# A vision-transformer block on one core: the convolution's normalised tokens laid out channel by channel

## The chip, the cores and the metric

The kernel runs on one core of a Trainium2 chip. The metric is the device time of one launch in microseconds, the median of three runs.

## The reference

128 images are cut into 196 patches of 16x16x3 and projected to 192 channels; with the class token each image has 197 tokens. Then comes a long convolution over the tokens (one filter for each channel) on layer-normalised tokens with a residual, and a mixture of four experts on layer-normalised tokens with a residual. Only the convolution matters here.

```python
h = concatenate([cls_tok, patches @ W_proj.T + b_proj], axis=1)      # (128, 197, 192)
n = _layernorm(h)                                                   # over the 192 channels
k = _implicit_filter(197, ...)                                      # (197, 192)
h = h + fft_conv(n, k) + n * bias                                   # causal, each channel by itself
h = h + experts(_layernorm(h))
```

## The kernel before

The tokens stay in SBUF as `H`, with the 128 images on the partitions. Stage A projects the patches, stage B convolves, stage C runs the experts; they follow one another. Stage B works through the 192 channels in 48 groups of four. For each group POOL multiplies the tokens by the reciprocal deviation and writes them in reversed order to `u`; TensorE transposes `u` (it is the stationary operand, the identity moves) in eight steps into PSUM; ScalarE copies the result to fp16, VectorE forms the fp16 remainder; TensorE then multiplies both with a skewed copy of the filter (24 matmuls), and VectorE adds the result to `H`. `u`, both transposed tiles and the result have two slots each. TensorE's order is turn(g+2), convolve(g), turn(g+3), convolve(g+1); turn(g+2) waits until VectorE has read the transposed tiles of group g, and VectorE's order is add(g), then the remainders of group g+2.

Of the kernel before, what the change touches and what calls it, by code (L numbers as in the profile page):

```python
# [6 lines left out]
P = 128  # L7
# [11 lines left out]
L = 1 + G * G  # L19
# [14 lines left out]
CG = 4  # L34
NCG = D // CG
L1 = L - P
# [505 lines left out]
def stage_b(nc, sem, sb, H, ident, kpad):  # L542

    with ExitStack() as st:
        v1 = sb(st, "v1", [P, L])
        rs = sb(st, "rs", [P, L])
        t1 = sb(st, "t1", [P, L])
        u = sb(st, "u", [P, 2, L, CG])
        uT0 = sb(st, "uT0", [P, 2, 2, CG * P], F16)
        uT1 = sb(st, "uT1", [L1, 2, 2, CG * P], F16)  # L550
        skew = sb(st, "skew", [P, SKEW_SLOTS, CG, L, 2], F16)
        tp0 = st.enter_context(nc.psum_tensor("tp0b", [P, 2, 512], F32))
        tp1 = st.enter_context(nc.psum_tensor("tp1b", [L1, 2, 512], F32))
        yps = st.enter_context(nc.psum_tensor("yps", [P, 2, CG, 256], F32))
        skew_in = [sem(f"skew_in{i}") for i in range(SKEW_SLOTS)]
        ln1, ln1_sqrt, normed, turned, highs, lows, conv, added = (
            sem(s) for s in ("ln1", "ln1_sqrt", "b_normed", "b_turned", "b_highs", "b_lows", "b_conv", "b_added"))
        block = st.enter_context(nc.Block())

        def skew_dma(sp, g, s):  # L560

            src = kpad[bass.ds(CG * g, CG), 0:L, :]
            src = bass.AP(src.tensor, src.offset, [[2, P], [2 * PADDED, CG], [1, 2 * L]])
            sp.dma_start(skew[:, s, :, :, :].rearrange("p c t h -> p c (t h)"), src).then_inc(skew_in[s], 16)

        @block.sync
        def _(sp):
            for s in range(SKEW_SLOTS):
                skew_dma(sp, s, s)
            with sp.Fori(1, NCG // SKEW_SLOTS) as it:  # L570
                for s in range(SKEW_SLOTS):
                    g = it * SKEW_SLOTS + s
                    sp.wait_ge(conv, g - SKEW_SLOTS + 1)
                    skew_dma(sp, g, s)

        @block.vector
        def _(dve):
            n = [0]

            def step(ins):  # L580
                ins.then_inc(ln1, 1)
                n[0] += 1
                dve.wait_ge(ln1, n[0])

            step(dve.tensor_scalar(v1[:, :], H[:, :, STAT0], 1.0 / D, EPS, ALU.mult, ALU.add))
            dve.wait_ge(ln1_sqrt, 1)
            step(dve.reciprocal(rs[:, :], t1[:, :]))
            step(dve.tensor_tensor(t1[:, :], rs[:, :], rs[:, :], ALU.mult))
            step(dve.tensor_tensor(t1[:, :], t1[:, :], v1[:, :], ALU.mult))
            step(dve.tensor_scalar(t1[:, :], t1[:, :], -0.5, 1.5, ALU.mult, ALU.add))  # L590
            step(dve.tensor_tensor(rs[:, :], rs[:, :], t1[:, :], ALU.mult))

            def low_parts(g, s):

                dve.wait_ge(highs, 2 * g + 1)
                wait(dve, conv, g - 1)
                dve.tensor_tensor(uT0[:, s, 1, :], tp0[:, s, :], uT0[:, s, 0, :], ALU.subtract).then_inc(lows, 1)
                dve.wait_ge(highs, 2 * g + 2)
                dve.tensor_tensor(uT1[:, s, 1, :], tp1[:, s, :], uT1[:, s, 0, :], ALU.subtract).then_inc(lows, 1)

            def add(g, s):
                dve.wait_ge(conv, g + 1)
                h = H[:, :, bass.ds(CG * g, CG)]
                dve.scalar_tensor_tensor(h, yps[:, s, :, 0:L].rearrange("p c t -> p t c"), 1 / KSCALE, h, ALU.mult,
                                         ALU.add).then_inc(added, 1)

            low_parts(0, 0)
            low_parts(1, 1)
            add(0, 0)
            low_parts(2, 0)  # L610
            add(1, 1)
            low_parts(3, 1)
            with dve.Fori(1, NCG // 2 - 1) as it:
                for s in range(2):
                    add(2 * it + s, s)
                    low_parts(2 * it + s + 2, s)
            for s in range(2):
                add(NCG - 2 + s, s)
            dve.wait_ge(added, NCG)

        @block.gpsimd
        def _(pool):
            pool.wait_ge(ln1, 6)

            def normalise(g, s):
                wait(pool, turned, g - 1)
                pool.tensor_tensor(u[:, s, ::-1, :], H[:, :, bass.ds(CG * g, CG)],  # L627
                                   rs[:, :].rearrange("p (t o) -> p t o", o=1).to_broadcast([P, L, CG]),
                                   ALU.mult).then_inc(normed, 1)

            normalise(0, 0)
            normalise(1, 1)
            with pool.Fori(1, NCG // 2) as it:
                for s in range(2):
                    normalise(2 * it + s, s)

        @block.scalar
        def _(act):
            act.wait_ge(ln1, 1)
            act.activation(t1[:, :], v1[:, :], ACT.Sqrt).then_inc(ln1_sqrt, 1)  # L640

            def high_parts(g, s):
                act.wait_ge(turned, g + 1)
                wait(act, conv, g - 1)
                act.activation(uT0[:, s, 0, :], tp0[:, s, :], ACT.Copy).then_inc(highs, 1)
                act.activation(uT1[:, s, 0, :], tp1[:, s, :], ACT.Copy).then_inc(highs, 1)

            high_parts(0, 0)
            high_parts(1, 1)
            with act.Fori(1, NCG // 2) as it:  # L650
                for s in range(2):
                    high_parts(2 * it + s, s)

        @block.tensor
        def _(pe):
            def turn(g, s):

                pe.wait_ge(normed, g + 1)
                wait(pe, lows, 2 * (g - 1))
                for c in range(CG):  # L660
                    pe.transpose(tp0[:, s, c * P:(c + 1) * P], u[:, s, L1:L, c], ident[:, :])
                for c in range(CG):
                    mm = pe.transpose(tp1[:, s, c * P:(c + 1) * P], u[:, s, 0:L1, c], ident[:, :])  # L663
                mm.then_inc(turned, 1)

            def convolve(g, s, slot, uses):
                pe.wait_ge(lows, 2 * g + 2)
                pe.wait_ge(skew_in[slot], 16 * uses)
                wait(pe, added, g - 1)
                for c in range(CG):  # L670
                    o = yps[:, s, c, :]
                    t = slice(c * P, (c + 1) * P)
                    for n, (part, h) in enumerate(((0, 0), (0, 1), (1, 0))):
                        pe.matmul(o[:, 0:L], uT0[:, s, part, t], skew[:, slot, c, :, h], start=(c % 2 == 0 and n == 0),
                                  stop=False, skip_group_check=True)
                    for part, h in ((0, 0), (0, 1), (1, 0)):
                        mm = pe.matmul(o[:, P:L], uT1[:, s, part, t], skew[0:L1, slot, c, P - L1:P, h], start=False,
                                       stop=True, skip_group_check=True)
                mm.then_inc(conv, 1)

            turn(0, 0)
            turn(1, 1)

            for s in range(SKEW_SLOTS):
                turn(s + 2, s % 2)
                convolve(s, s % 2, s, 1)
            with pe.Fori(1, NCG // SKEW_SLOTS - 1) as it:
                for s in range(SKEW_SLOTS):
                    g = it * SKEW_SLOTS + s
                    turn(g + 2, s % 2)  # L690
                    convolve(g, s % 2, s, it + 1)
            for s in range(SKEW_SLOTS):
                g = NCG - SKEW_SLOTS + s
                if g + 2 < NCG:
                    turn(g + 2, s % 2)
                convolve(g, s % 2, s, NCG // SKEW_SLOTS)
# [34 lines left out]
def wait(eng, sem, value):  # L731

    if isinstance(value, int) and value <= 0:
        return
    eng.wait_ge(sem, value)
# [844 lines left out]
```

## Time and profile before

| what | value |
|---|---|
| time, median of 3 (lowest to highest) | 1458.04 us (1457.85 to 1458.14) |
| time of the profiled execution | 1457.11 us |
| its span | 1455.1 us |
| PE busy | 1329.0 us (91%) |
| DVE busy | 1157.1 us (80%) |
| ACT busy | 842.8 us (58%) |
| POOL busy | 607.0 us (42%) |
| stage B, first normalise to last add | starts at 465.3 us and 593.6 us |

PE, DVE, ACT and POOL are TensorE, VectorE, ScalarE and GpSimd; PEld is the load of TensorE's stationary operand, which overlaps PE. The span is what the profiler saw from the first instruction to the last.

### The profile page before, as it was taken

Reading aid. Unit: us, or ns where it says so; the run is one execution under the profiler, and the core shown is the slowest. Engines: PE = TensorE matmul, PEld = TensorE weight load, DVE = VectorE, ACT = ScalarE, POOL = GpSimd, SP = SyncE. Lnnn points to the kernel's source line nnn. Section 1 sums busy time; section 2 is a strip of 40 time slices with the busy share of each in tenths; the row PEclk is TensorE's granted clock in tenths of the full one; section 3 lists DMA queues with packets and bytes.
Section 4 is the critical chain, followed back from the end, with each engine's and each line's share of the span. In section 5 each row is a group of like instructions: output and inputs, shape, how many; then the busy total and the mean of one; then the engine's idle time right before and its main releaser. Section 6 shows DMA issues by size and latency. Waiting matters only on the chain. (4 is left out here: it accounts for less than half of the span.)

```text
span 1455.1 us, 45668 instructions
## 1 busy us (share of the span) xinstructions
PE 1329.0 (91%) x14582; PEld 1267.8 (87%) x14582; DVE 1157.1 (80%) x2517; ACT 842.8 (58%) x1589; POOL 607.0 (42%) x659
## 2 busy tenths in 40 slices
PE   6999999999996999445499999999999999999996
PEld 5989999999996999335499999899998999999995
DVE  4788676766766888799889998998887888888884
ACT  3667555555553444256477776566665666666662
POOL 1122111211212666137477772377776333333333
PEclk9999999999998999655599999999999999999998
DMA  9755744555441555302323321233333221221120
GB/s 306 261 183 196 303 152 152 206 210 189 151 152 46 146 161 159 126 9 81 135 93 104 105 95 57 62 104 109 106 110 98 62 62 58 60 62 59 58 62 17
DMA packets 79359, 177.09 MB, mean 122 GB/s; under 512 B 11564, under 2 KB 60190, under 8 KB 78574
## 3 DMA queue, kind: packets, MB, share of 16 engines
q1 hardware_dynamic: 54786, 123.78, 25.8%
q0 software_dynamic: 19648, 40.12, 8.0%
q10 hardware_dynamic: 4780, 11.20, 2.3%
q8 instruction: 98, 1.61, 0.5%
q14 instruction: 47, 0.39, 0.1%
HBM read 129.46 MB, written 46.28 MB: 121 GB/s over the span
## 5 line engine op out<-in xcount | busy, mean ns | idle before, releaser
L1398 PE MATMUL cps<-H,w1s 128*128 128x256 f16 x3060 | 435.5, 274 | 2.5 <-DVE H L1141 2.5
L1414 PE MATMUL cps<-w2s,H 128*128 x3672 | 402.5, 246 | 4.2 <-DVE H L1141 4.2
L1289 ACT ACTIVATE H<-cps,b1s 128x256 f32<-128x256 f32 x612 | 288.1, 471 | 201.0 <-PE cps L1398 186.4
L1509 POOL DMA_INDIRECT out<-H x204 | 218.1, 1069 | 293.2 <-issue 292.5
L1414 PEld LDWEIGHTS cps<-w2s,H 128*128 128x128 f16 x3672 | 321.0, 98 | 19.9 <-issue 5.9
L1398 PEld LDWEIGHTS cps<-H,w1s 128*128 x3060 | 290.1, 98 | 26.5 <-issue 3.1
L314 PE MATMUL acc<-wp,xh 128*128 128x193 f16 x1176 | 291.6, 248 | 7.7 <-DVE xl L432 3.8
L316 PE MATMUL acc<-wp,xh 128*128 128x193 f16 x1176 | 292.1, 248 | 0.0
L317 PE MATMUL acc<-wp,xl 128*128 128x193 f16 x1176 | 291.4, 248 | 0.0
L432 DVE TENSOR_TENSOR xl<-tp,xh 128x896 f16<-128x896 f32 x168 | 183.0, 1089 | 119.1 <-ACT xh L228 118.7
L228 ACT ACTIVATE xh<-tp 128x896 f16<-128x896 f32 x168 | 154.0, 916 | 183.4 <-PE tp L297 178.7
L869 POOL DMA_INDIRECT rows<-H,dest x197 | 201.2, 1021 | 88.9 <-issue 59.1
L523 POOL COPY H<-xr 128x384 f32<-128x384 f32 x168 | 89.0, 530 | 350.8 <-PE tp L297 335.1
L1150 DVE TENSOR_TENSOR H<-H 128x512 f16<-128x512 f32 x306 | 212.3, 694 | 10.5
L1148 DVE CAST H<-H 128x512 f16<-128x512 f32 x306 | 132.1, 432 | 86.4 <-ACT H L1289 78.2
L314 PEld LDWEIGHTS acc<-wp,xh 128*128 128x128 f16 x1176 | 114.9, 98 | 15.4 <-issue 5.5
L297 PE MATMUL tp<-ident,H 128*128 128x128 f32 x840 | 121.6, 276 | 6.8 <-ACT H L235 6.8
L316 PEld LDWEIGHTS acc<-wp,xh 128*128 128x128 f16 x1176 | 114.7, 98 | 1.7
L317 PEld LDWEIGHTS acc<-wp,xl 128*128 128x128 f16 x1176 | 115.5, 98 | 0.1
L1276 ACT ACTIVATE H<-H 128x192 f32<-128x192 f32 x204 | 99.3, 536 | 12.3 <-DMA H<-rows 12.3
L297 PEld LDWEIGHTS tp<-ident,H 128*128 128x128 f32 x840 | 97.0, 143 | 6.8 <-issue 6.8
L627 POOL TENSOR_TENSOR u<-H,rs 128x788 f32<-128x788 f32 x48 | 76.7, 1598 | 59.9 <-PE tp1b L663 42.5
(193 smaller groups left out, 1873.4 us busy)
## 6 DMA issues: line engine op xcount, KB each, us to landing
xr<-x SPq DMA_DIRECT2D x84, 896.0 KB, 4.5
H<-rows SPq DMA_DIRECT2D x102, 196.0 KB
skew<-kpad SPq DMA_DIRECT2D x48, 394.0 KB, 3.4
wsplit<-H ACTq DMA_DIRECT2D x1, 5376.0 KB, 15.1
out<-H POOLq DMA_INDIRECT x204
rows<-H,dest POOLq DMA_INDIRECT x197, 2.4
w1s<-wsplit SPq DMA_DIRECT2D x2, 1536.0 KB, 9.6
H<-w ACTq DMA_DIRECT2D x1, 2304.0 KB, 40.4
```

Source lines behind the costliest of these rows:

```text
L228: act.activation(xh[:, n % 2, :], tp[n % 2][:, 0:HT], ACT.Copy).then_inc(high, 1)
L297: mm = pe.transpose(tp[n % 2][:, i * P:(i + 1) * P], piece[:, i % 4 * P:i % 4 * P + P], ident[:, :])
L314: pe.matmul(o, xh[:, s, t], wp[:, 0, k, :], start=(k == 0 and i % 2 == 0), stop=False, skip_group_check=True)
L316: pe.matmul(o, xh[:, s, t], wp[:, 1, k, :], start=False, stop=False, skip_group_check=True)
L317: mm = pe.matmul(o, xl[:, s, t], wp[:, 0, k, :], start=False, stop=(k == KC - 1), skip_group_check=True)
L432: dve.tensor_tensor(xl[:, n % 2, :], tp[n % 2][:, 0:HT], xh[:, n % 2, :], ALU.subtract).then_inc(low, 1)
L869: pool.indirect_dma_start(out=rows, out_offset=bass.IndirectOffsetOnAxis(ap=place, axis=0), in_=source, in_offset=None, bounds_check=E * R ...
L1150: dve.tensor_tensor(gl[:, s, b:b + 2, :], gel[:, b:b + 2, :], gh[:, s, b:b + 2, :], ALU.subtract).then_inc(gs_done, 1)
L1289: act.activation(gel[:, b, :], ps[:, b % 3, 0:TS], ACT.Gelu, bias=b1s[:, bass.ds(NB * ex + b, 1)], scale=1 / WSCALE).then_inc(gel_done, 1)
L1398: mm = pe.matmul(o, w1s[:, h, bass.ds(ex * HID + part * W1F + b * P, P)], mov, start=(n == 0), stop=(n == 4))
L1414: mm = pe.matmul(o, g[:, s, b, t], w2s[:, h, bass.ds(ex * (NB * D) + b * D, D)], start=(b == 0 and j == 0 and n == 0), stop=(b == NB - 1 a ...
L1509: pool.indirect_dma_start(out=out_rows, out_offset=bass.IndirectOffsetOnAxis(ap=zi[:, slot, j:j + 1], axis=0), in_=z[:, slot, j, 0:D], in_ ...
```

## The change

`u` is stored as [slot, channel, token] in place of [slot, token, channel]. POOL reads and computes in the same order (token outside, channel inside) but writes successive channels 788 bytes apart; each transpose reads the tokens of its channel side by side, where it read every fourth element before.

```diff
-        u = sb(st, "u", [P, 2, L, CG])
+        u = sb(st, "u", [P, 2, CG, L])
...
             def normalise(g, s):
                 wait(pool, turned, g - 1)
-                pool.tensor_tensor(u[:, s, ::-1, :], H[:, :, bass.ds(CG * g, CG)],
+                pool.tensor_tensor(u[:, s, :, ::-1].rearrange("p c t -> p t c"), H[:, :, bass.ds(CG * g, CG)],
                                    rs[:, :].rearrange("p (t o) -> p t o", o=1).to_broadcast([P, L, CG]),
                                    ALU.mult).then_inc(normed, 1)
...
                 for c in range(CG):
-                    pe.transpose(tp0[:, s, c * P:(c + 1) * P], u[:, s, L1:L, c], ident[:, :])
+                    pe.transpose(tp0[:, s, c * P:(c + 1) * P], u[:, s, c, L1:L], ident[:, :])
                 for c in range(CG):
-                    mm = pe.transpose(tp1[:, s, c * P:(c + 1) * P], u[:, s, 0:L1, c], ident[:, :])
+                    mm = pe.transpose(tp1[:, s, c * P:(c + 1) * P], u[:, s, c, 0:L1], ident[:, :])
                 mm.then_inc(turned, 1)
```

## Rows read from the trace of the kernel before

**Rows 1.** Timeline of stage B: start us, duration us, engine, line, operation, count.
```profile
540.74 0.73 PE L661 MATMUL tp0b<-ident,u 128*128 128x128 f32 x4
...
541.05 0.98 DVE L604 SCALAR_TENSOR_TENSOR H<-yps,H 128x788 f32 x1 [0.38 <-PE yps L677]
...
541.80 0.43 PE L674 MATMUL yps<-skew,uT 128*128 128x197 f16 x3
...
542.54 0.68 DVE L599 TENSOR_TENSOR uT<-tp1b,uT 69x512 f16<-69x512 f32 x1
...
543.29 0.73 PE L661 MATMUL tp0b<-ident,u 128*128 128x128 f32 x4
```

**Rows 2.** Timeline of stage A, seven transposes of contiguous data and the matmul behind them.
```profile
332.24 0.92 PE L297 MATMUL tp<-ident,H 128*128 128x128 f32 x7
333.00 0.25 PE L314 MATMUL acc<-wp,xh 128*128 128x193 f16 x1
```

**Rows 3.** Page, part 5: POOL's group of the normalisation.
```profile
L627 POOL TENSOR_TENSOR u<-H,rs 128x788 f32<-128x788 f32 x48 | 76.7, 1598 | 59.9 <-PE tp1b L663 42.5
```

## The prediction

> In stage B TensorE runs without a gap: one group takes 543.29 - 540.74 = 2.55 us, of which the eight transposes hold it 541.80 - 540.74 = 1.06 us, or 0.13 us each [rows 1]. In stage A a transpose of contiguous data of the same shape costs (333.00 - 332.24) / 7 = 0.11 us [rows 2]. So the new layout should take about 0.19 us from each group's turn.
>
> TensorE is not alone at its limit, though. VectorE's add starts at 541.05 and its second remainder ends at 542.54 + 0.68 = 543.22, only 0.07 us before the turn that waits for it [rows 1]. With two slots, a loop over two groups holds one turn and convolution on TensorE and one add with two remainders on VectorE, one after the other; both it and TensorE's own work now give about 2.55 us a group. Taking 0.19 us from the turn shortens the loop by half of that, so I expect a group to take about 2.46 us, with VectorE's wait turning up in front of the turns. Over some 46 groups this is 0.09 x 46 = 4.1 us. If the first load hides less than I count, it is nearer 3 us; if VectorE's chain gives way, up to 0.19 x 46 = 8.7 us.
>
> POOL's work is off the path: 1.6 us of each 2.55 us, idle for the rest [rows 1, 3]. Its step of 788 bytes between writes may make it slower; up to half as long again, 2.4 us, still fits.
>
> The strongest way to the other side is that POOL's scattered writes double its instruction to 3.2 us [rows 3], so that POOL sets the pace and the kernel ends about 0.7 x 46 = 32 us later, near 1490 us.
>
> I predict 1453.9 us, with a range of 1449.5 to 1457.6 us; chances 0.62 for faster by over 0.2%, 0.25 for within 0.2%, 0.13 for slower.

## The result, and the profile after

The kernel takes 1453.4 us (median of 11 runs, 1451.34 to 1455.76) where the kernel before, timed alongside, takes 1457.67 us (median of 11, 1454.37 to 1459.12). The ratio is 0.9978 with a 95% interval of 0.9971 to 0.9986: faster by 0.22%, or 0.0022 x 1457.67 = 3.2 us (2.0 to 4.2 us by the interval). The two medians lie further apart, 4.3 us; the means of the same runs, 1456.82 and 1453.56 us, lie 3.3 us apart.

The trace of the changed kernel, by the tile `u` (engine, operation, count; duration min/median/max in ns; first and last start in us):

```profile
L661 PEld LDWEIGHTS tp0b<-ident,u x192: 137/141/230, 466.2 to 583.0; 128*128 128x128 f32 x192
L661 PE MATMUL tp0b<-ident,u x192: 272/273/474, 466.2 to 583.1; 128*128 128x128 f32 x192
L663 PEld LDWEIGHTS tp1b<-ident,u x192: 141/141/241, 466.9 to 583.5; 128*69 128x69 f32 x192
L627 POOL TENSOR_TENSOR u<-H,rs x48: 1588/1607/1612, 464.6 to 579.0; 128x788 f32<-128x788 f32 x48
```

The same view of the kernel before:

```profile
L661 PEld LDWEIGHTS tp0b<-ident,u x192: 195/212/226, 467.0 to 587.1; 128*128 128x128 f32 x192
L663 PEld LDWEIGHTS tp1b<-ident,u x192: 201/222/237, 467.7 to 587.6; 128*69 128x69 f32 x192
```

A load of the stationary operand falls from 212 and 222 ns to 141 ns. A turn does not save eight times that difference, which would be 0.6 us, as loads overlap one another. Before the change the eight loads of a turn take 0.56 and 0.59 us for four each:

```profile
543.27 0.56 PEld L661 LDWEIGHTS tp0b<-ident,u 128*128 128x128 f32 x4
...
543.74 0.59 PEld L663 LDWEIGHTS tp1b<-ident,u 128*69 128x69 f32 x4
```

After it they take 0.42 and 0.47 us, as the timeline below shows. POOL's instruction goes from a mean of 1598 ns [rows 3] to 1606 ns: the scattered write costs nothing worth naming.

The timeline of the changed kernel in the middle of stage B, which answers to [rows 1] (start us, duration us, engine, line, operation, count):

```profile
539.89 0.68 DVE L599 TENSOR_TENSOR uT<-tp1b,uT 69x512 f16<-69x512 f32 x1
...
540.29 0.22 PEld L677 LDWEIGHTS yps<-skew,uT 69*128 69x128 f16 x3
...
540.62 0.42 PEld L661 LDWEIGHTS tp0b<-ident,u 128*128 128x128 f32 x4
...
542.27 0.68 DVE L599 TENSOR_TENSOR uT<-tp1b,uT 69x512 f16<-69x512 f32 x1
...
542.86 0.22 PEld L677 LDWEIGHTS yps<-skew,uT 69*128 69x128 f16 x3
...
543.02 0.42 PEld L661 LDWEIGHTS tp0b<-ident,u 128*128 128x128 f32 x4
543.05 0.62 PE L661 MATMUL tp0b<-ident,u 128*128 128x128 f32 x4
...
543.40 0.47 PEld L663 LDWEIGHTS tp1b<-ident,u 128*69 128x69 f32 x4
...
543.95 0.43 PE L674 MATMUL yps<-skew,uT 128*128 128x197 f16 x3
...
545.58 0.42 PEld L661 LDWEIGHTS tp0b<-ident,u 128*128 128x128 f32 x4
```

The turn at 543.05 takes 543.95 - 543.05 = 0.90 us instead of 1.06. But the two turns start differently. VectorE's last remainder ahead of the turn at 540.62 ends at 539.89 + 0.68 = 540.57, while the last loads of the convolution ended at 540.29 + 0.22 = 540.51: TensorE's loader stands idle for 0.11 us and goes on 0.05 us after VectorE. The turn at 543.02 finds VectorE done at 542.95 and follows the convolution's loads without a gap. So the groups alternate, from first load to first load: 543.02 - 540.62 = 2.40 us, then 545.58 - 543.02 = 2.56 us. Before the change, too, the turn's first load came 0.05 us after VectorE's end (543.27 against 543.22 [rows 1]), but without a gap on the loader.

The pace over the whole loop is read from an instruction that VectorE's queue runs once before each of the 44 adds in the middle (first and last start). Before, then after:

```profile
L604 DVEq FUSED_REGOPS  x44: 57/57/65, 479.7 to 589.5; - x44
```
```profile
L604 DVEq FUSED_REGOPS  x44: 57/57/65, 478.8 to 585.4; - x44
```

That is (589.5 - 479.7) / 43 = 2.553 us a group before and (585.4 - 478.8) / 43 = 2.479 us after, 0.074 us less; over 46 groups 3.4 us. From the first normalisation to the start of the last add, stage B takes 589.4 - 464.6 = 124.8 us instead of 593.6 - 465.3 = 128.3 us.

The windows by engine (us in each window; busy time and count of PE, PEld, DVE, ACT, POOL; granted clock, DMA share, GB/s) show the loader's gaps. Before, then after:

```profile
520.00:540.00 20.00, 20.00 (x254) 19.91 (x251) 16.93 (x25) 8.61 (x16) 12.36 (x9) 1.00 0.52 156
```
```profile
520.00:540.00 20.00, 20.00 (x262) 19.46 (x258) 17.53 (x26) 8.62 (x16) 13.02 (x9) 1.00 0.57 162
```

PEld is idle for 0.54 us of 20 us after and for 0.09 us before. PE's own column stays full because the modelled ends of the matmuls cover such short gaps.

The two profiled executions differ by only 1.35 us (1457.11 and 1455.76 us), as stages A and C vary from one execution to the next by more than this change is worth. From the last add to the end of the span it is 1455.1 - 593.6 = 861.5 us before and 1453.7 - 589.4 = 864.3 us after; the four traces of the experiments lie between 862.6 and 864.5 us there. With the time ahead of the first normalisation, what lies outside stage B adds up to between 1325.3 and 1330.1 us in the six traces. The three traces with adjacent reads have the higher sums; whether that is chance no run shows.

### The profile page after: what moved, and what is told of

Read it like the earlier page. It is cut to its first block and busy times, and to the rows that moved or that the text cites. A ratio compares the mean times of both kernels' runs of the same rounds, so it can differ in the third digit from the quotient of the medians.

```text
span 1453.7 us, 45668 instructions
## 1 busy us (share of the span) xinstructions
PE 1329.7 (91%) x14582; PEld 1264.7 (87%) x14582; DVE 1157.8 (80%) x2517; ACT 843.6 (58%) x1589; POOL 607.1 (42%) x659
## 3 DMA queue, kind: packets, MB, share of 16 engines
q8 instruction: 98, 1.61, 0.5%
## 5 line engine op out<-in xcount | busy, mean ns | idle before, releaser
L627 POOL TENSOR_TENSOR u<-H,rs 128x788 f32<-128x788 f32 x48 | 77.0, 1606 | 56.3 <-PE tp1b L663 38.9
```

## The experiments

The kernel before, timed alongside all four, took 1456.87 us (median of 29, 1454.73 to 1460.28).

**VectorE's order changed, with the new layout.** The remainders of group g+2 are formed before group g is added, so the turn that overwrites their source waits less long.

```diff
                 for s in range(2):
-                    add(2 * it + s, s)
                     low_parts(2 * it + s + 2, s)
+                    add(2 * it + s, s)
```

(The first two groups ahead of the loop are exchanged likewise.)

> New layout, and VectorE forms the remainders of group g+2 before it adds group g; no work is left out. Theory (with the new layout TensorE's turn is held up in every second group by VectorE's chain add, remainder, remainder): the turn is released earlier, VectorE's wait in front of the turn goes, and the pace falls from 2.48 us to the 2.40 us that the undisturbed groups of the changed kernel show; over 46 groups another 3.7 us, so about 0.9978 - 0.0025 = 0.995 of the time of the kernel before. Rival (the new layout saves TensorE no more than the 0.07 us a group that the pace shows, and VectorE's order does not matter): the pace stays at 2.48 us and the ratio at 0.998.

Measured: 1450.5 us (median of 6), ratio to the kernel before 0.9954 (0.9939 to 0.9969). Its trace, VectorE's queue and one window:

```profile
L604 DVEq FUSED_REGOPS  x44: 57/57/65, 480.0 to 582.9; - x44
```
```profile
520.00:540.00 20.00, 20.00 (x270) 19.92 (x269) 18.05 (x27) 9.27 (x18) 13.22 (x9) 1.00 0.58 163
```

The pace is (582.9 - 480.0) / 43 = 2.393 us, and the loader has no gap any more (19.92 us of 20). The changed kernel does lose part of the layout's saving to VectorE's chain. The rival, that TensorE saves no more than 0.07 us a group, falls.

**VectorE's order changed, with the old layout.** The same edit in the kernel before.

> Old layout, with VectorE's order alone changed in the same way; no work is left out. Theory (in the kernel before TensorE's own 2.55 us a group set the pace, with the four-byte elements read 16 bytes apart): nothing changes, pace 2.55 us, ratio between 0.999 and 1.001. Rival (VectorE's chain set the pace before as well, and the layout is only one way to shorten the loop): the pace falls to about 2.48 us or less and the ratio to about 0.998.

Measured: 1455.97 us (median of 12), ratio 0.9996 (0.9987 to 1.0004).

```profile
L604 DVEq FUSED_REGOPS  x44: 57/57/65, 477.4 to 586.7; - x44
```
```profile
520.00:540.00 20.00, 20.00 (x256) 19.91 (x255) 17.19 (x24) 8.30 (x17) 12.72 (x8) 1.00 0.55 161
```

The pace is (586.7 - 477.4) / 43 = 2.542 us, 0.011 us a group below the kernel before. So before the change TensorE's own work set the pace, and VectorE's chain, just in time, took at most a hundredth of a microsecond. Together with the run above: the order alone is worth 0.01 us a group, the layout alone 0.07, both together 0.16.

**Only the reads changed.**

```diff
+                flat = u[:, s, :, :].rearrange("p t c -> p (t c)")
...
-                    pe.transpose(tp0[:, s, c * P:(c + 1) * P], u[:, s, L1:L, c], ident[:, :])
+                    pe.transpose(tp0[:, s, c * P:(c + 1) * P], flat[:, c * L + L1:(c + 1) * L], ident[:, :])
...
-                    mm = pe.transpose(tp1[:, s, c * P:(c + 1) * P], u[:, s, 0:L1, c], ident[:, :])
+                    mm = pe.transpose(tp1[:, s, c * P:(c + 1) * P], flat[:, c * L:c * L + L1], ident[:, :])
```

> POOL writes as before (four channels of a token side by side), and TensorE's transposes read 128 or 69 adjacent elements of the same tile; the transposes therefore take wrong tokens. Theory (the whole gain comes from the adjacent read of the stationary operand): loads of 0.14 us in place of 0.21 us, pace 2.48 us, ratio 0.998, POOL's instruction 1.60 us. Rival (POOL's way of writing, through how it shares memory with VectorE or TensorE, has a part in it): the loads or the pace lie between those of before and of the changed kernel.

Measured: 1454.36 us (median of 10), ratio 0.9982 (0.9973 to 0.9992). By tile, then VectorE's queue (the edit moves TensorE's lines down by one):

```profile
L662 PEld LDWEIGHTS tp0b<-ident,u x192: 137/141/231, 467.2 to 584.0; 128*128 128x128 f32 x192
L664 PEld LDWEIGHTS tp1b<-ident,u x192: 141/141/242, 467.9 to 584.5; 128*69 128x69 f32 x192
L627 POOL TENSOR_TENSOR u<-H,rs x48: 1580/1598/1606, 465.6 to 580.0; 128x788 f32<-128x788 f32 x48
```
```profile
L604 DVEq FUSED_REGOPS  x44: 57/57/65, 479.8 to 586.4; - x44
```

Loads of 141 ns and a pace of (586.4 - 479.8) / 43 = 2.479 us: those of the changed kernel to the last digit.

**Only the writes changed.**

```diff
-        u = sb(st, "u", [P, 2, L, CG])
+        u = sb(st, "u", [P, 2, CG, L])
...
-                pool.tensor_tensor(u[:, s, ::-1, :], H[:, :, bass.ds(CG * g, CG)],
+                pool.tensor_tensor(u[:, s, :, ::-1].rearrange("p c t -> p t c"), H[:, :, bass.ds(CG * g, CG)],
...
+                mixed = u[:, s, :, :].rearrange("p c t -> p (c t)").rearrange("p (t c) -> p t c", c=CG)
...
-                    pe.transpose(tp0[:, s, c * P:(c + 1) * P], u[:, s, L1:L, c], ident[:, :])
+                    pe.transpose(tp0[:, s, c * P:(c + 1) * P], mixed[:, L1:L, c], ident[:, :])
...
-                    mm = pe.transpose(tp1[:, s, c * P:(c + 1) * P], u[:, s, 0:L1, c], ident[:, :])
+                    mm = pe.transpose(tp1[:, s, c * P:(c + 1) * P], mixed[:, 0:L1, c], ident[:, :])
```

> POOL writes as in the changed kernel (channels 788 bytes apart), and TensorE's transposes read every fourth element of the tile as before; the transposes therefore take wrong tokens. Theory (the write costs and gives nothing): loads of 0.21 us, pace 2.55 us, ratio between 0.999 and 1.001, POOL's instruction 1.61 us. Rival (the write pattern matters by itself): a pace that differs from 2.55 us by more than 0.02 us.

Measured: 1456.89 us (median of 10), ratio 1.0001 (0.9992 to 1.0010).

```profile
L662 PEld LDWEIGHTS tp0b<-ident,u x192: 195/212/226, 464.3 to 583.7; 128*128 128x128 f32 x192
L627 POOL TENSOR_TENSOR u<-H,rs x48: 1582/1610/1627, 462.7 to 579.6; 128x788 f32<-128x788 f32 x48
```
```profile
L604 DVEq FUSED_REGOPS  x44: 57/57/65, 476.3 to 586.2; - x44
```

Loads of 212 ns and (586.2 - 476.3) / 43 = 2.556 us a group: the kernel before. POOL's way of writing has no part in the outcome.

## Why the prediction was right, and which terms were too large

The main cause of the outcome: TensorE loads the transposes' stationary operand faster when its four-byte elements lie side by side than when they lie 16 bytes apart (141 ns against 212 and 222 ns), and in the convolution stage TensorE's work set the pace, the time that one group of four channels takes. (Below, a turn is the group's eight transposes; the remainders are VectorE's two subtractions from the transposed tiles, for which the turn two groups later waits.) With only the reads made contiguous and POOL's writes left as they were, the kernel took 0.9982 of the time of before and its pace was 2.479 us a group, the same as that of the changed kernel; with only the writes changed it took 1.0001. The pace of before was 2.553 us. The difference of 0.074 us over some 46 groups is 3.4 us, and the whole kernel became 0.22% faster (0.14% to 0.29%), about 3.2 us.

- **What bounded the stage.** The prediction said that TensorE ran without a gap, and that VectorE's chain of one add and two remainders was only just in time for the turn that waits for it. Both hold. With VectorE's order exchanged in the old layout (the remainders of group g+2 formed before group g is added, which releases the turn earlier), the kernel took 0.9996 of its time (0.9987 to 1.0004), and the pace went from 2.553 to 2.542 us: in the old layout that chain cost no more than about 0.01 us a group.
- **What a turn saves.** The prediction priced a contiguous transpose at 0.11 us, from seven of them in a row in the first stage, against 0.13 us, and so took 0.19 us from each turn of eight. The turn went from 1.06 to 0.90 us, and a group that waits for nothing from 2.55 to 2.40 us: 0.15 to 0.16 us. The term was too large by about a fifth. In the changed kernel's trace the later transposes of such a turn do start 0.11 us apart, as priced, but the first holds TensorE for 0.13 us, which the price left out. The prediction had allowed for a first load that hides less, with a gain nearer 3 us.
- **What of it reaches the end.** The prediction had a loop over two groups, through one turn with its convolution and one chain of VectorE, give back half of the saving, 0.09 us a group and 4.1 us in all. The realised 0.074 us is half of the true 0.15 us. The wait shows where it was expected, but in every second group only: there the part of TensorE that loads the stationary operand stands idle for 0.11 us and goes on 0.05 us after VectorE's last remainder, while the next turn finds VectorE done. With the new layout and VectorE's order exchanged, all work kept, the gaps vanished, the pace fell to 2.393 us and the kernel took 0.9954 of the time before (0.9939 to 0.9969). Of this further 0.086 us, 0.011 us is what the exchange gave with the old layout too; the rest is the other half of the saving. So the wait, and not the size of the saving, limited the gain.
- **POOL.** The risk named was that the scattered writes might slow POOL until it set the pace. Its instruction went from 1.60 to 1.61 us. The prediction allowed for 2.4 us; nothing of that kind happened.
- **The time.** 1453.9 us was forecast as the likeliest, 1453.4 us was measured. That closeness is partly luck: the forecast started from 1458.04 us, the median of three executions, where eleven have a median of 1457.67 us and a mean of 1456.8 us; with the terms as measured the sum is 3.4 us and not 4.1 us; and single executions of one kernel spread over 4 to 6 us. The best chance went to faster by over 0.2%: the 0.22% measured is on that side, but its interval reaches down to 0.14%.

Why scattered elements load more slowly stays open. The Trainium skill, page "SBUF — State Buffer", section "Door 1: The DMA port swizzle", says that an access pays when it moves to a new line of 16 bytes, which a step of four fp32 elements does at each element. At TensorE's upper clock the traces agree in direction, with 212 ns against 141 ns for 128 such elements. POOL's writes, with 788 bytes between successive channels, paid next to nothing (1607 against 1599 ns), and that lines of this size are the reason was not tested with other steps.

## What to carry to other kernels

A saving on the engine that sets the pace is worth its full size only until the next loop closes: look how long before the waiting instruction starts the other engine's result arrives, less the time of the hand-over. Here both were 0.05 us, so there was no slack, and with two buffers half of the saving came back. Then ask whether the second engine can do the piece that releases the waiting instruction first; here that exchange gave nothing by itself (0.01 us a group) and doubled the gain of the layout. Where one engine writes an array that TensorE reads as its stationary operand, put the scattered side on the writer if it has time to spare, as POOL had here.

## What the runs showed of the hardware that was not expected

In this kernel the contiguous read gained nothing while TensorE was at its lower clock. The first turns of the stage follow a pause of over 10 us; in the windows that hold them (us in each; busy time and count of PE, PEld, DVE, ACT, POOL; granted clock, DMA share, GB/s) the granted clock is 0.50, the lower level of 1.2 GHz. Before, then after:

```profile
465.00:472.00 7.00, 4.58 (x20) 4.22 (x21) 2.22 (x5) 2.15 (x4) 5.87 (x4) 0.50 0.38 122
```
```profile
465.00:471.00 6.00, 4.33 (x19) 3.98 (x20) 1.74 (x3) 2.16 (x4) 5.22 (x4) 0.50 0.29 94
```

Four loads take the same time with either layout there, as the timelines show; the brackets hold the pause ahead of the first load. Before, then after:

```profile
466.96 0.73 PEld L661 LDWEIGHTS tp0b<-ident,u 128*128 128x128 f32 x4 [10.68 <-POOL u L627]
467.67 0.88 PEld L663 LDWEIGHTS tp1b<-ident,u 128*69 128x69 f32 x4
```
```profile
466.20 0.71 PEld L661 LDWEIGHTS tp0b<-ident,u 128*128 128x128 f32 x4 [10.70 <-POOL u L627]
466.90 0.88 PEld L663 LDWEIGHTS tp1b<-ident,u 128*69 128x69 f32 x4
```

So four loads of 69 columns take 0.88 us at the lower clock with either step. At the upper clock, in the middle of the stage, the same four take 0.59 us with scattered elements and 0.47 us with adjacent ones. Why the step costs nothing at the lower clock is not shown.

A load of 69 columns takes as long as one of 128: 141 ns each in the changed kernel. The Trainium skill, page "TensorE: Matmul & The Clock Gate", section "LDWEIGHTS (loading the stationary operand)", has the time of a load in proportion to the columns; for these fp32 transposes the recorded durations don't follow it, and the measurement decides.

POOL wrote with a step of 788 bytes between successive channels within 1% as fast as with four adjacent ones: 1607 against 1599 ns for 788 elements.
